# One input-map product per chunk for a linear recurrence, with rotation and scan on 64 rows instead of 128

**Profiler page.** How to read it: one execution, slowest core, us unless ns; L and a number is a source line. 1 busy time by engine, 2 the same in 40 slices (tenths; PEclk the granted TensorE clock), 3 DMA queues, 4 the chain that set the end, 5 groups by cost and what they waited for, 6 DMA issues and landing times.

```text
span 454.4 us, 9025 instructions
## 1 busy us (share of the span) xinstructions
PE 396.5 (87%) x3310; PEld 303.3 (67%) x3310; DVE 328.9 (72%) x649; ACT 187.3 (41%) x311; POOL 200.4 (44%) x261
## 2 busy tenths in 40 slices
PE   5677977788998999998998999899999889877794
PEld 2365655556875887677876887588768667655473
DVE  7797668764989598867887697859895866586153
ACT  3871230172337332743256233823283227315421
POOL 5248144154426641674329442755163424423413
PEclk9989988899999999999999999999999999999999
DMA  6800390066007410471009100830055003700000
GB/s 192 293 1 0 67 99 25 3 82 81 1 3 90 52 48 1 62 82 50 0 15 124 52 1 2 108 57 1 1 80 63 25 0 61 83 23 4 1 23 25
DMA packets 23085, 22.55 MB, mean 50 GB/s; under 512 B 2947, under 2 KB 22531, under 8 KB 23043
## 3 DMA queue, kind: packets, MB, share of 16 engines
q1 hardware_dynamic: 23046, 21.99, 29.8%
HBM read 7.08 MB, written 2.10 MB: 20 GB/s over the span
## 4 chain that ended last, share of the span: by engine, by line
PE 43%; DVE 30%; issue 10%; POOL 8%; ACT 6%; DMA 1%; DVEq 0%; POOLq 0%; ACTq 0%; SPq 0%
PE ffn_ps L1144 12%; PE ffn_side L1158 6%; DVE h L739 4%; DVE stats L728 4%; DVE nmax L832 3%; PE att_side L1273 3%; PE att_ps L1175 3%; ACT pexp L560 3%; POOL rstd L378 3%; PE att_ps L1168 2%; PE att_side L1115 2%; DVE up L777 2%; PE att_side L1242 2%; DVE nmax L835 2%; PE att_ps L1192 2%
## 5 line engine op out<-in xcount | busy, mean ns | idle before, releaser
L394 POOL TENSOR_TENSOR hid_lo<-hid,hid_hi 128x512 f16<-128x512 f32 x64 | 74.5, 1169 | 67.8 <-ACT hid_hi L533 67.6
L777 DVE SCALAR_TENSOR_TENSOR up<-th,ffn_ps 128x512 f32<-128x512 f32 x64 | 43.7, 683 | 40.4 <-ACT th L528 24.1
L528 ACT ACTIVATE th<-ffn_ps,k_tanh 128x512 f32<-128x512 f32 x64 | 44.3, 692 | 68.5 <-PE ffn_ps L1144 68.5
L421 POOL TENSOR_SCALAR_AFFINE_SELECT pexp<-pexp 128x512 f32<-128x512 f32 x64 | 53.4, 861 | 30.1 <-ACT pexp L560 30.1
L1158 PE MATMUL ffn_side<-wd_q,hid_hi 128*128 128x256 f16 x256 | 58.1, 274 | 7.5 <-POOL hid_lo L394 7.3
L375 POOL TENSOR_SCALAR vs<-mv 128x2 f32<-128x2 f32 x32 | 6.5, 202 | 128.6 <-DVE mv L733 128.1
L1158 PE MATMUL ffn_side<-wd_q,hid_lo 128*128 128x256 f16 x256 | 57.9, 274 | 0.0
L533 ACT CAST hid_hi<-hid 128x512 f16<-128x512 f32 x64 | 40.0, 625 | 37.2 <-DVE hid L782 31.2
L560 ACT ACTIVATE pexp<-att_ps 128x1024 f32<-128x1024 f32 x64 | 48.9, 827 | 5.0 <-PE att_ps L1224 4.8
L782 DVE SCALAR_TENSOR_TENSOR hid<-up,ffn_ps 128x512 f32<-128x512 f32 x64 | 43.7, 683 | 6.0 <-PE ffn_ps L1144 3.1
L832 DVE TENSOR_REDUCE nmax<-att_ps 128x4 f32<-128x1024 f32 x32 | 38.9, 1215 | 3.7 <-PE att_ps L1192 3.4
(11 more groups left out here) (174 smaller groups left out, 868.2 us busy)
## 6 DMA issues: line engine op xcount, KB each, us to landing
w_f<-parts SPq DMA_DIRECT2D x48, 128.0 KB, 5.2
q_even<-parts SPq DMA_DIRECT2D x24, 128.0 KB, 4.2
k_even<-parts SPq DMA_DIRECT2D x24, 128.0 KB, 5.6
xin<-in_x SPq DMA_DIRECT2D x8, 256.0 KB, 2.7
out<-x SPq DMA_DIRECT2D x8, 256.0 KB, 2.2
w_f<-in_w_up SPq DMA_DIRECT2D x1, 1024.0 KB, 9.0
w_f<-in_w_gate SPq DMA_DIRECT2D x1, 1024.0 KB, 11.1
w_f<-in_w_down SPq DMA_DIRECT2D x1, 1024.0 KB, 13.6
```

The source lines that it names most:

```text
L394: g.tensor_tensor(hid_lo[:, 2 * u:2 * u + 2], hid[:, u % 2], hid_hi[:, 2 * u:2 * u + 2], ALU.subtract).then_inc(s_hlo[f], 1)
L421: g.affine_select(out=blocks, in_=blocks, compare_op=ALU.is_ge, fill=0.0, base=0, pattern=[[0, HG], [1, P]], channel_multiplier=-1).then_i ...
L528: a.activation(th[:, u % 2], ffn_ps[2 * u % 3][:, :], ACT.Tanh, scale=k_tanh[:, 0:1]).then_inc(s_th[f], 1)
L777: v.scalar_tensor_tensor(up1[:, u % 2], th[:, u % 2], 1.0, ffn_ps[k % 3][:, :], ALU.add, ALU.mult).then_inc(s_up1[f], 1)
```

**Timings so far.**

| | before |
|---|---|
| median of 3 runs | 456.56 us (456.48 to 458.14) |
| the profiled execution | 456.16 us, span 454.4 us |
| TensorE matmul busy | 396.5 us (87%) |
| VectorE busy | 328.9 us (72%) |
| ScalarE, GpSimd busy | 187.3 us (41%), 200.4 us (44%) |
| chain that ended last | TensorE 43%, VectorE 30%, issue 10%, GpSimd 8% |

**Task.**

```python
# the block that the change touches
gamma = jnp.sqrt(jnp.clip(1.0 - mag * mag, 0.0))
Bu_re = jnp.einsum('btd,nd->btn', x, gamma[:, None] * B_re)
Bu_im = jnp.einsum('btd,nd->btn', x, gamma[:, None] * B_im)
def step(h, bu):                       # scanned over the 256 steps
    new_re = A_re * h_re - A_im * h_im + bu_re
    new_im = A_re * h_im + A_im * h_re + bu_im
y = einsum('btn,dn->btd', H_re, C_re) - einsum('btn,dn->btd', H_im, C_im) + D * x
```

**Change tried.** The input maps of a chunk become one product of 128 weight columns per half of the features: the columns 64 to 191 of the laid-out maps, which hold real, imaginary (the end of the first map) and imaginary, real (the start of the second), so that rows 0 to 63 of the result have one order and rows 64 to 127 the other. VectorE's rotation reads both halves of the rows and writes rows 0 to 63; sum and scan run on 64 rows. The rotation back is two multiplications, one for each half of the rows of `rec_o`, and its table `rot_out` gets a second plane. The output map stays.

```diff
-        rot_out = sb("rot_out", [P, T], F32)
+        rot_out = sb("rot_out", [P, 2, T], F32)
...
                 dve.wait_ge(s_bu, q + 1)
-                v.scalar_tensor_tensor(rec[:, 0], att_side[:, 0:T], col[:, 5:6], cos_t[:, :], ALU.mult, ALU.mult)
-                v.scalar_tensor_tensor(rec[:, 1], att_side[:, T:2 * T], col[:, 12:13], sin_t[:, :], ALU.mult,
+
+                lo, hi = slice(0, 2 * NST), slice(2 * NST, P)
+                v.scalar_tensor_tensor(rec[lo, 0], att_side[lo, 0:T], col[lo, 5:6], cos_t[lo, :], ALU.mult, ALU.mult)
+                v.scalar_tensor_tensor(rec[lo, 1], att_side[hi, 0:T], col[lo, 12:13], sin_t[lo, :], ALU.mult,
                                        ALU.mult).then_inc(s_rot, 1)
                 dve.wait_ge(s_rot, q * 2 + 1)
-                v.tensor_tensor(rec[:, 2], rec[:, 0], rec[:, 1], ALU.add).then_inc(s_rot, 1)
+                v.tensor_tensor(rec[lo, 2], rec[lo, 0], rec[lo, 1], ALU.add).then_inc(s_rot, 1)
                 dve.wait_ge(s_rot, q * 2 + 2)
-                v.tensor_tensor_scan(rec[:, 3], decay[:, :], rec[:, 2], 0.0, ALU.mult, ALU.add).then_inc(s_rec, 1)
+                v.tensor_tensor_scan(rec[lo, 3], decay[lo, :], rec[lo, 2], 0.0, ALU.mult, ALU.add).then_inc(s_rec, 1)
                 dve.wait_ge(s_rec, q * 2 + 1)
-                v.tensor_tensor(rec_o[:, :], rec[:, 3], rot_out[:, :], ALU.mult).then_inc(s_rec, 1)
+                v.tensor_tensor(rec_o[lo, :], rec[lo, 3], rot_out[lo, 0], ALU.mult)
+                v.tensor_tensor(rec_o[hi, :], rec[lo, 3], rot_out[lo, 1], ALU.mult).then_inc(s_rec, 1)
...
-            v.tensor_scalar(rot_out[0:2 * NST], cos_t[0:2 * NST, :], sgn[0:2 * NST, 0:1], None, ALU.mult)
-            link(v.tensor_scalar(rot_out[2 * NST:], sin_t[2 * NST:, :], -1.0, None, ALU.mult))
+            v.tensor_scalar(rot_out[0:2 * NST, 0], cos_t[0:2 * NST, :], sgn[0:2 * NST, 0:1], None, ALU.mult)
+            link(v.tensor_scalar(rot_out[0:2 * NST, 1], sin_t[0:2 * NST, :], -1.0, None, ALU.mult))
...
                 pe.wait_ge(s_hi[0], q + 1)
-                for m in range(2):
-                    for c in range(KD):
-                        ins = t_.matmul(att_side[:, m * T:(m + 1) * T], bu_w[:, c, m], hT[0][:, c],
-                                        start=(c == 0), stop=(c == KD - 1))
+                for c in range(KD):
+
+                    both = bu_w[:, c].rearrange("p m n -> p (m n)")[:, 2 * NST:6 * NST]
+                    ins = t_.matmul(att_side[:, 0:T], both, hT[0][:, c], start=(c == 0), stop=(c == KD - 1))
                 ins.then_inc(s_bu, 1)
```

**Effect.** The kernel now needs 1.1% more time.

| | before | after |
|---|---|---|
| median | 456.52 us (6 runs) | 461.82 us (6 runs, 461.36 to 464.67) |
| ratio to before | | 1.0111 (95% interval 1.0085 to 1.0136) |
| the profiled execution | 456.16 us, span 454.4 us | 461.52 us, span 459.8 us |
| mean granted TensorE clock | 0.985 | 0.976 |

The kernel became slower by 5.3 us, about 1.1%. On the page of the kernel after, part 1 (busy time, share of the span, instructions) shows what changed in sum: TensorE has 32 instructions and 3.4 us less, VectorE 8 instructions and 6.4 us more.

What follows compares the result with a forecast made beforehand. The limit was a chain of waits over TensorE up to input maps and scores, then VectorE's row maxima, recurrence and residuals. -0.25 + 0.4 + 0.6, about +0.7 us on 456.56 us, gave 457.0 us, between 454.5 and 459.0 us.

Steps and rivals of the forecast that it cites:

- A pass gains at most 0.43 us and then pays about 0.38 us, -0.05 us: Repeated passes: shorter input maps save row maximum's idle time, the split multiplication lengthens the recurrence; -0.25 us over five passes.
- At most 0.43 us of the freed time reaches the end: Per pass, TensorE frees about 0.87 us, but the row maximum behind the input maps sat idle only 0.43 us.
- The first chunk pays 0.4 us: First chunk's recurrence, on the chain: shorter input maps gain nothing, one more VectorE instruction costs 0.4 us.
- The second chunk pays up to 0.8 us, the third nothing, since it had waited 0.4 us for the input maps: Second chunk's recurrence: extra instruction up to 0.8 us; in one chunk the rotation's 0.4 us wait pays for its extra instruction.
- The rival: Freed 0.87 us carries through all eight chunks, TensorE the limit, extra instruction hidden: 449.6 us; faster by over 0.5%: 0.18.

**Why the prediction was wrong.**

The main cause of the slowdown is the one instruction that the change adds on VectorE: the closing multiplication in two halves. Put alone into the kernel before, it cost 6.6 us (463.11 against 456.5 us, interval of the ratio 1.0097 to 1.0171), at least as much as the whole change (461.82 us, 1.0085 to 1.0136). Taken out of the changed kernel, it gave 3.4 us back (458.43 us). What should have paid for it, the halved input maps, gave nothing when made alone (457.6 us, ratio 0.9994 to 1.0042). The forecast of 457.0 us, at most 459.0 us, went wrong in the sizes on both sides of the sum. That sum was -0.25 us for five passes, 0.4 for the first chunk and 0.6 for the second (together 0.75, which makes 457.3 us). The traces show 1.3, 1.5 and 1.0 us there, 0.9 us in the third chunk and 1.06 us behind the passes, which the sum had at nothing, and some 0.4 us given back at the end: 5.4 us of span.

- **A pass gains at most 0.43 us and then pays about 0.38 us, -0.05 us.** The mechanism was right, but a pass cost about +0.26 us (the difference between the traces grows from 3.42 to 4.71 us over five passes). In the pass that the forecast had read the idle 0.43 us did vanish. But from the first closing multiplication to the next instruction VectorE took 0.88 us instead of 0.34 us: +0.54 us, not 0.38, with the second rotation 0.09 us later as well. The price of 0.34 to 0.40 us had been read from neighbours that overlap, where the next instruction starts before the last one's 0.42 or 0.47 us are over (the row that the forecast names for it shows the 0.34 alone). The two halves write to rows 0 and 64, and there each starts only when the one before has ended (0.43 and 0.45 us apart). The Trainium skill, page "VectorE: DVE Perf Modes", section "Two Vector instructions with no wait between them", says that an instruction whose input or output starts in another group of 32 rows than the last one of that memory is held until every earlier Vector instruction has finished. The traces agree: 0.39 us between two rotations that read the same rows, 0.48 us where the second reads from row 64.
- **At most 0.43 us of the freed time reaches the end.** The bound was read from one pass and counted five times. In the kernel before, VectorE's wait ahead of that row maximum was 0.43 us in two of the five passes, 0.19 us in two and 0.13 us in one. And it had a second wait right behind it, from work that the change does not touch: with the halved input maps alone TensorE came to the feed-forward's down product sooner and waited there, 0.31 and 0.42 us in one pass, for GpSimd's low halves of the hidden product, and VectorE waited 0.25 us for the down product. From the last hidden product ahead of the recurrence to the residual, two passes went from 5.28 and 5.29 to 5.09 us and three stayed at 5.09; the five passes gained 0.8 us together. Beside the longer recurrence the halved maps were worth more, since VectorE then came to the residual later than the down product: the split multiplication alone took 5.53 to 5.83 us there, the changed kernel 5.38 or 5.39, on average 0.29 us less.
- **The first chunk pays 0.4 us.** It paid 1.5 us. 0.46 us is the extra instruction. The rest is TensorE's clock, which the forecast did not look at: the filling matmuls (which only keep TensorE busy) ended 1.49 us sooner, 0.89 us of it by the shorter input maps and the rest because these started sooner, where the kernel before had waited for a transfer; with the extra instruction's 0.46 us TensorE idled 3.82 instead of 1.87 us before the output map, the granted clock went to 0.50 (1.2 GHz), and output map and total took 2.3 instead of 1.25 us on the chain. With nine more filling matmuls the output map was back at 1.15 us, and the whole kernel at 460.95 us. The length of the idle time alone does not set it: behind 3.32 and 3.54 us (halved maps alone, and the changed kernel without the second multiplication) the output map took 1.20 and 1.28 us and the clock fell toward its end, as it did behind 1.86 us in the kernel with more filling; behind 2.71 us, in the kernel before with the split multiplication alone, it did not fall there.
- **The second chunk pays up to 0.8 us, the third nothing, since it had waited 0.4 us for the input maps.** The second paid 1.0 us, close to the upper price, though the sum had only 0.6 us for it. The third paid 0.9 us: the wait of 0.41 us vanished, but the extra multiplication took 0.85 us and the addition ahead of it 1.24 instead of 0.85 us. In both chunks GpSimd runs the skip connection at that time. The Trainium skill, page "GPSIMD Engine Reference", section "1. Specifications", says that GpSimd shares its SBUF interfaces with VectorE and contends with Vector instructions that have two SBUF inputs. The traces agree in time: 0.85 us beside GpSimd's work, 0.42 us without it; no run here moved that work away. The longer gap also left TensorE idle before the next scores, which ran at half clock, so that the row maximum waited 0.96 instead of 0.33 us.
- **The rival.** The forecast named only a way to be faster (449.6 us, if all freed time came through). The halved input maps alone show that it does not. It gave a slower outcome a chance of 0.16 but worked out none, though its own rows held a price for one: a multiplication of 0.77 us in the second chunk, which the sum took at 0.6 us there and, set off against the wait, at nothing in the third.

Beyond the instruction, the clock has a share. The mean granted clock of the profiled execution went from 0.985 to 0.976. Executions of the kernel before with a mean of 0.978 took 457.6 to 458.0 us, those of the changed kernel with 0.978 took 461.4 to 462.4 us. So about 4 us remain at an equal mean clock, and the clock accounts for some 1 to 1.5 us of the 5.3 us (an estimate: an equal mean does not put the falls in the same places). In the same way, at 0.978, three executions of the kernel with the split multiplication alone took 463.0 to 463.9 us, and three of the changed kernel without the second multiplication 457.1 to 458.6 us: the instruction carries the loss at an equal mean clock too. Open is why the granted clock falls in the down product behind the passes, which costs 1.06 us in the changed kernel: the halved maps alone and the kernel with more filling have that fall too; the split multiplication alone, the changed kernel without the second multiplication and the kernel before do not, and how far those matmuls are shifted in time (0.3, 3.6 and 4.7 us with the fall, 4.4 and 6.0 us without) gives no order. Each of these is the trace of one execution, and executions of the kernel before differ by up to 2.9 us (455.62 to 458.49 us, mean clock 0.985 to 0.974), so a fall need not belong to a kernel.

**What to carry to other kernels.**

Price an added instruction on the chain by the worst stage it runs in and without overlap with its neighbours: here up to 0.85 us against 0.38. Price a saved wait in every pass, and by the wait that comes next behind it: the 0.43 us read from one pass were worth 0.2 us in two passes and nothing in three when the input maps were halved alone. Splitting an operation by rows saved nothing on VectorE here: one of 0.42 us on 128 rows became two of 0.42 us on 64. Where matmuls only fill time before a wait, shortening the work ahead of them lengthens TensorE's idle time, so look at the granted clock behind it; nine more filling matmuls gave 0.9 us back here.

**What the runs showed of the hardware.**

- Half the rows took the same time: the closing multiplication of 256 columns took 0.42 us on 128 rows and 0.42 us on 64, the scan 0.69 and 0.68 us.
- Two neighbouring VectorE instructions without a wait between them start 0.34 to 0.39 us apart when they stay on the same start rows, and 0.43 to 0.48 us, the full time of the first, when input or output starts at another half.
- A multiplication of two SBUF operands on 64 rows took 0.85 us while GpSimd ran, 0.42 us otherwise.
- Behind 3.82 us of idle time TensorE's granted clock was at 0.50, behind 1.87 us at 1.00, with the same output map next. The idle time alone gives no rule: behind 3.32 and 3.54 us it fell to 0.50 only at the end of that output map, behind 1.86 us at its end as well, and behind 2.71 us not at all there.
